# Where VectorE quantizes the weight chunks of a transformer layer: thirds of 39 chunks in the projections in place of 45 whole ones

### Which function is being tuned?

```python
xn = _layernorm(x, axis=-1)
x = x + attn(xn, Wq, bq, Wk, bk, Wv, bv, Wo, bo) + ffn(xn, ln_w, ln_b, W1, b1, W2, b2)

def mx_quant(x):          # blocks of 32 along the contraction
    amax = jnp.max(jnp.abs(xb), axis=-1, keepdims=True)
    scale = jnp.exp2(jnp.floor(jnp.log2(amax)) - 6)
    return jnp.clip(jnp.round(xb / scale), -128, 127) * scale

def mx_linear(x, W, b):
    return bf16_round(jnp.einsum('btk,ok->bto', mx_quant(x), mx_quant(W)) + b)
```

### What does the change do?

The planner spreads thirds of a chunk in place of whole chunks: a third is put behind an entry once 3.55 us of slack have gathered (before: a chunk once 9.3 us had). The thirds are numbered through, an incomplete last chunk is dropped, and the plan comes to 39 chunks in place of 45. VectorE runs the third of that number behind the entry, and SyncE stores and loads behind each last third. Attention still takes 81 chunks, so that 8 are left for the output projection in place of 2; nothing else in the program is altered.

```diff
 QAFTER = {}
+QCOST = 3.55
@@ def _spread():
-        if slack >= 9.3:
-            QAFTER[n] = 1
+        if slack >= QCOST:
+            QAFTER[n] = done
             done += 1
-            slack -= 9.3
-    return done
+            slack -= QCOST
+    for n in [n for n in QAFTER if QAFTER[n] >= done // 3 * 3]:
+        del QAFTER[n]
+    return done // 3
@@ SyncE
-                for _ in range(QAFTER.get(n, 0)):
+                if n in QAFTER and QAFTER[n] % 3 == 2:
                     after_q(c)
                     c += 1
@@ VectorE
-                for _ in range(QAFTER.get(n, 0)):
-                    for part in range(3):
-                        quant(c, part)
-                    c += 1
+                if n in QAFTER:
+                    quant(QAFTER[n] // 3, QAFTER[n] % 3)
```

### Where does the old version spend its time?

One profiled execution on the slowest core, in us unless ns is written; L12 is line 12 of the kernel. 1 busy time (PEld: TensorE's weight loads), 2 busy tenths in 40 slices (PEclk: granted clock), 3 DMA queues, 4 the chain that ended last, 5 costly groups with the idle time before them and its releaser, 6 DMA issues.

```text
span 4562.8 us, 70305 instructions; the slowest of 8 cores (4529.0 to 4562.8 us)
## 1 busy us (share of the span) xinstructions
PE 4183.9 (92%) x25536; PEld 2144.1 (47%) x25536; DVE 2719.2 (60%) x3116; ACT 1816.7 (40%) x1964; POOL 473.6 (10%) x627
## 2 busy tenths in 40 slices
PE   3797889869979499999999999999999999999999
PEld 1343333334434266666666665444444444444444
DVE  3776687767787688888888883821055610561051
ACT  2413211131111399999999995300233003300300
POOL 1031233202130000000000000011000110011011
PEclk8798999989989799999999999999999999999999
DMA  9644434555536646454545758389555884477465
GB/s 236 217 102 134 111 91 101 117 168 125 153 102 176 192 161 198 173 199 170 195 171 183 234 182 234 107 185 257 168 152 169 198 242 148 165 207 216 158 188 179
DMA packets 245804, 782.83 MB, mean 172 GB/s; under 512 B 56224, under 2 KB 113408, under 8 KB 199904
## 3 DMA queue, kind: packets, MB, share of 16 engines
q1 hardware_dynamic: 147136, 583.06, 40.1%
q0 software_dynamic: 36320, 119.51, 13.5%
q10 hardware_dynamic: 62016, 75.77, 4.8%
HBM read 646.16 MB, written 176.16 MB: 180 GB/s over the span
## 4 chain that ended last, share of the span: by engine, by line
PE 73%; DVE 11%; DMA 6%; issue 5%; ACT 3%; SPq 1%; ACTq 1%; POOL 1%; DVEq 0%; POOLq 0%
PE psum L889 18%; PE psum L873 15%; PE psum L790 9%; PE psum L745 9%; PE psum L769 9%; PE psum L846 5%; PE psum L820 5%; PE psum L742 3%; DMA w1q<-qout 3%; DVE qout L1146 2%; ACT pt L1002 2%; DVE qam L1130 2%; DVE qin L1140 2%; DMA xb_a<-xs 1%; DVE t L1170 1%
## 5 line engine op out<-in xcount | busy, mean ns | idle before, releaser
L1002 ACT ACTIVATE pt<-psum,cneg 128x1024 bf16<-128x1024 f32 x1024 | 1105.3, 1116 | 135.5 <-PE psum L790 133.5
L1333 DVE TENSOR_REDUCE pam<-g 128x128 bf16<-128x4096 bf16 x32 | 229.2, 7162 | 540.4 <-ACT g L1062 476.1
L1146 DVE TENSOR_TENSOR qout<-qin,qsc 128x2048 bf16<-128x2048 int8 x128 | 496.4, 3878 | 79.7 <-DMA w1q<-qout 68.8
L873 PE MATMUL psum<-xlt_b,w1t 128*128 128x512 bf16 x2048 | 442.5, 379 | 0.0
L915 ACT ACTIVATE sq<-stage 128x512 bf16<-128x512 bf16 x192 | 120.9, 630 | 683.7 <-POOL stage L423 683.7
L1070 ACT ACTIVATE h<-psum,b_s 128x512 bf16<-128x512 f32 x64 | 44.0, 687 | 848.5 <-PE psum L889 848.5
L769 PE MATMUL psum<-vh_a,pt 128*128 128x129 bf16 x4096 | 323.5, 220 | 63.0 <-DVE an L1285 63.0
L769 PEld LDWEIGHTS psum<-vh_a,pt 128*128 128x128 bf16 x4096 | 277.8, 98 | 185.8 <-issue 65.7
L745 PE MATMUL psum<-xnt,w_a 128*128 128x512 bf16 x1536 | 353.2, 392 | 6.3 <-DVE t L1170 6.3
L769 PEld LDWEIGHTS psum<-vh_b,pt 128*128 128x128 bf16 x4096 | 276.2, 97 | 121.1 <-issue 0.8
L790 PE MATMUL psum<-qt_a,kt_a 128*128 128x512 bf16 x1024 | 305.7, 380 | 18.5 <-ACT pt L1002 17.2
(11 more groups left out here) (147 smaller groups left out, 5376.6 us busy)
## 6 DMA issues: line engine op xcount, KB each, us to landing
w1t<-w1q SPq DMA_DIRECT2D x192, 512.0 KB, 4.2
qin<-w1h SPq DMA_DIRECT2D x64, 1024.0 KB, 9.2
qin<-w2h SPq DMA_DIRECT2D x64, 1024.0 KB, 7.4
w1q<-qout SPq DMA_DIRECT2D x64, 512.0 KB
w2q<-qout SPq DMA_DIRECT2D x32, 1024.0 KB
w2t_a<-w2q SPq DMA_DIRECT2D x32, 1024.0 KB, 7.6
w2t_b<-w2q SPq DMA_DIRECT2D x32, 1024.0 KB, 7.5
w2t_c<-w2q SPq DMA_DIRECT2D x32, 1024.0 KB, 9.0
```

Of the source, the lines that this page charges most:

```text
L873: mm = t.matmul(bk(RING[(NCI + n) % 8]), w1t[f % 6][:, kt, :], xlt[tb % 2][:, kt, :], start=(kt == 0), stop=(kt == KT - 1))
L1002: sc.activation(pt[:, gp % NPT, :], psum[:, 2 * (gp % 2):2 * (gp % 2) + 2, :].rearrange("p a b -> p (a b)"), AF.Exp, bias=cneg[:, h:h + 1] ...
L1146: v.tensor_tensor(qout[:, :, k * 64:(k + 1) * 64], x8.rearrange("p (o j) -> p j o", j=32), bcast_mid(qsc[:], 32, 64), ALU.mult).then_inc(s ...
L1333: mark(v.tensor_reduce(pam[:], x.rearrange("p j t -> p t j"), AX.X, ALU.max, apply_absolute_value=True))
```

### What were the times without the change?

| | |
|---|---|
| median of 3 runs | 4569.43 us |
| profiled execution, its own time | 4564.35 us |
| its span on core 2, the slowest | 4562.8 us |
| spans of the 8 cores | 4529.0 to 4562.8 us |
| PE busy | 4183.9 us (92%) |
| DVE busy | 2719.2 us (60%) |
| ACT busy | 1816.7 us (40%) |
| one chunk on DVE, its three long operations, mean | 2.279 + 2.293 + 3.878 us |
| projections, 300 to 1400 us: PE busy of 150 us, lowest and highest stretch | 111.41 and 139.33 us |
| attention proper, 2000 to 2400 us: ACT, PE and DVE busy of 400 us | 376.92, 388.75 and 349.15 us |
| output projection, 2800 to 2860 us: PE and DVE busy of 60 us | 60.00 and 0.00 us |

### Faster or slower?

The kernel now needs 2.4% less time.

The changed kernel takes 4459.22 us (median of 4 runs, 4454.53 to 4460.31). Its ratio to the kernel before is 0.9758, with a 95% interval of 0.9734 to 0.9781: 2.4% faster, where 0.7% was forecast (4537 us), and outside the range of 4502 to 4572 us. The profiled execution took 4458.64 us; its slowest core is core 6, with a span of 4457.1 us (before: core 2, 4562.8 us).

A forecast was written before the change was run, and what follows sets the result against it. The prediction took TensorE to set the pace where the change acts, VectorE costing time only where TensorE waits. Its terms, 20 + 45 - 33 = 32 us faster, gave 4537 us, between 4502 and 4572.

The forecast's parts named there:

- Projections, forecast 20 us: Projections: thirds of at most 3.9 us in place of 9.5 us chunks win back about 20 us of TensorE's waits.
- the chain's own latency: Projections: most single waits for the squares, 3 to 5 us, look like the time the chain itself takes.
- Start of attention, forecast 45 us: Start of attention: VectorE done 35 to 40 us earlier; first wait goes, second halves, about 45 us won.
- the second wait: Start of attention: TensorE's further 30.88 us stand, with a stored pair landing late behind SyncE's list, was to halve.
- Output projection, forecast 33 us lost: Output projection: six more chunks, loads queued behind gelu input, delay gelu's output; TensorE stands about 33 us.
- The other side: Slower case, about 4590 us: six chunks cost 60 us, attention wins 30, projections 10; no chance of its own given.

### Why was the prediction right in its direction and wrong in its size?

The main cause: in the projections, a whole chunk held VectorE for some 10 us in front of rope products, its own work on the K and Q tiles. GpSimd adds these and ScalarE squares the result, and TensorE needs the squares for its next norm sums. TensorE stood 3 to 6 us at a time in front of those sums (once 12.83 us), and behind each of these 16 waits it ran slowed, at half clock behind nearly all (for 4 us behind one of 5.78 us). Thirds of at most 3.9 us let the rope products through sooner, and fewer chunks left less in front of them. The projections became 116.0 us shorter (attention's first matmul at 1379.0 in place of 1495.0 us): TensorE's waits for the squares fell from 76.5 to 14.2 us, its waits for rope products from 15.5 to none, and its busy time from 994.05 to 952.55 us (under 5 us of it by missing records) as the granted clock rose from 0.92 to 0.97. With the thirds alone, all 45 chunks kept in the projections, this stage won 64 us and the kernel took 0.9804 of the time before: the waits for the squares fell to 47.6 us, those for rope products to 5.2. With the smaller number alone, in whole chunks, the stage won 34 us and the kernel took 0.997: the waits for rope products went, those for the squares stayed at 65.2 us. So neither part does it alone, and 18 of the 116 us come only with both. Moving only the norm sums one tile later in the kernel before won 64 us in the stage, which shows that these waits, and not VectorE's load as such, are where the time was lost.

**Projections, forecast 20 us, measured 116.** This is the step that failed. The prediction took most single waits for the squares, 3 to 5 us, for "the chain's own latency". The rows of before already spoke against it: there were 16 such waits, while norm sums follow 48 times, and where they are not among the 16 TensorE ran on into them without a stop. A chain that fits two times out of three has no latency of that size. The chain takes 2.3 us of rope products, 1.27 us on GpSimd and 0.63 us on ScalarE, 4.2 us, and two output tiles give it about 7 us. What was over that came, for 15 of the 16, with a whole chunk in front: their waits ended 16 to 22 us after such a chunk had started, and no sum that was reached without a wait lay at that distance. The longest two waits (12.83 us for the squares, 9.21 us for rope products) come right behind a stand of VectorE, 10.01 us for a store inside a chunk, and one of 2.80 us had no chunk near it.

**The clock, not in the forecast.** Behind a wait of 5.78 us the granted clock was 0.50 for the next 4 us; behind waits of 1.64 us after the change it was 1.00. TensorE's busy time in the stage fell by some 37 to 41 us with the same matmuls, about a third of the stage's 116 us. The forecast's sum counted waits only at their own length, so idle time is not all that TensorE lost. The length of a wait alone does not tell what it costs: behind one and the same wait of 1.57 us the clock was 0.50 before the change and 1.00 after it.

**Start of attention, forecast 45 us, measured 36.** VectorE did finish its planned chunks sooner, 7.5 us behind attention's first matmul in place of 53.2, and the wait of 32.08 us went. That the second wait, for a store issued late, would halve missed: it is 29.82 us, before 30.88. SyncE issues the next store only behind its list for attention, and as TensorE also came to this point 32 us sooner, the two moved together.

**Output projection, forecast 33 us lost, measured 46.3.** The forecast had six more chunks wait for loads behind the gelu input and push the quantizing of gelu's output back, until TensorE stands. That mechanism was right, the term too small. The third chunk's data came only 76.8 us into the stage, and six chunks took 72.5 us in place of the 63 forecast, with waits for stores of up to 7.59 us. TensorE's wait was 44.39 us. With whole chunks in the same number it was 54.10 us; with no chunk moved there was none, as before.

**The other side.** The strongest case made for a slower kernel was that the six chunks cost 60 us, attention gains only 30 and the projections only 10. The first two did both come about in part (46.3 and 36 us), but against 116 us they decided nothing. The forecast of no more than 2% either way, given at 0.94, rested on the projections' 20 us and fell with it.

**Thirds or fewer chunks.** In thirds, 45 chunks ended at 4463.9 us and 39 at 4457.1 us on the slowest core. The smaller number bought 52 us in the projections (1430.7 to 1379.0) and gave 46.9 us back after the output projection (1568.4 against 1615.3 us). Whether it is the shorter block or the more even spacing of thirds that counts was not told apart: both came with the same edit. Nor was the wait for stores inside a chunk taken away by itself. Also not tried was thirds together with later norm sums.

### What carries over to other kernels?

Background work on an in-order engine is to be priced by the block it puts in front of what the critical engine waits for, and not only by its sum: here the same work in pieces of 2 to 4 us in place of 10 was worth 64 us in the stage, taking 13% of it away in whole pieces 34 us, and moving the point where TensorE needs the result one tile later, with no work taken away, 64 us. Before a short, repeated wait is put down to latency, count how often the same place is passed without one, and add up the chain from its durations. A wait of TensorE is to be charged with the slow stretch behind it as well (here about 40 us of busy time beside 75 us of idle time), and work moved out of one stage is to be placed where its loads don't queue behind a bulk transfer.

### What did the runs show of the hardware?

GpSimd's add of rope products takes 1.27 us, but 4.83 us when it starts together with VectorE's last third, which itself keeps its 3.87 us; and the middle third takes 3.23 us in place of 2.29 when it starts while such an add is running. From the timeline of the kernel after:

```profile
542.12 1.27 POOL L426 TENSOR_TENSOR stage<-t,t 128x512 bf16<-128x512 f32 x1 [2.19 <-DVE t L1173]
542.30 3.23 DVE L1143 TENSOR_TENSOR qin<-qin,qiv 128x2048 int8<-128x2048 f32 x1
...
556.25 3.87 DVE L1149 TENSOR_TENSOR qout<-qin,qsc 128x2048 bf16<-128x2048 int8 x1
556.36 4.83 POOL L426 TENSOR_TENSOR stage<-t,t 128x512 bf16<-128x512 f32 x1 [2.02 <-DVE t L1173]
...
561.29 0.63 ACT L918 ACTIVATE sq<-stage 128x512 bf16<-128x512 bf16 x1 [6.22 <-POOL stage L426]
...
562.18 0.40 PE L731 MATMUL psum<-sq,ones 128*32 128x512 bf16 x4 [1.64 <-ACT sq L918]
```

Both operations of VectorE read two inputs from SBUF. In both pairs the times fit an engine that comes second and stands until the first is done: the add that starts 0.11 us after the third ends 1.07 us behind it, and the middle third ends 2.14 us behind the add. The Trainium skill ("GPSIMD Engine Reference", section "1. Specifications") says that GpSimd shares its SBUF interfaces with VectorE and contends with it when VectorE's instruction has two SBUF inputs; the trace agrees. In whole chunks this never showed (the longest such add before was 1.31 us), because the first third, which reads one input, always came directly behind the rope products. With thirds the mean add rose from 1.267 to 1.557 us, 56 us in sum, and the last rows above follow one such add into one of the waits of 1.64 us that are left.
